# A path table computed one row per step, its column blocks as lanes with TensorE handing over the block edges

## The edit

A lane is now a block of 64 columns, 8 lanes for each of the two halves. A step (53 of them) computes one row of each block by one minimum and one scan; block b works two steps behind block b-1. The scan starts from the last value of the block before it in the same row: TensorE moves that column, one partition up, into a cell of PSUM for each lane (`edges`), and the scan reads its initial value there. There is no shuffle. Costs of the first 14 steps are placed by TensorE (`feed`, six of those steps between the edges of steps 4 to 8), the others are stored row by row and loaded in lanes of 65 columns, of which the first is a zero. ScalarE's copies are two per pair of steps instead of three per wave, and the signs one instruction instead of two. The rounding and remainder of the last three experts' weights moves from the table's stage into the FFN's. GpSimd builds other constant matrices.

```diff
-    FIRST = 5
-    OUTER = P // CB
-    CUTS = (FIRST, 8, 14, NS)
+    NK = 2 * NS - 1
+    SP = CB + 1
+    FED = 14
+    EARLY = 4
+    CUTS = (FED, 22, 36, NK)
...
-    VB = (5, 7)
-    DF = [1] + [(6, 4)[b % 2] for b in range(1, len(PAIRS))]
+    VB = 7
+    DF = [7] + [(6, 4)[b % 2] for b in range(1, len(PAIRS))]
+    EB = (1, 5)
     SUMB = 2
     HB = 2 * 32
+    LN = 2 * NB
+    FEEDS = {4: 8, 5: 10, 6: 11, 7: 12, 8: 13}
+    STEPS = {k: k - 8 for k in range(8, 14)} | {k: k // 2 - 1 for k in range(14, NK, 2)}
+    CODES = {12: 0, 15: 1, 17: 2, 20: 3} | {k: (k - 7) // 4 for k in range(23, NK, 4)}
+    SIGNS = {5: 0, 6: 1, 7: 2} | {w: (w - 3) // 2 for w in range(9, NS, 2)}
+    LEFTS = {14: 0, 16: 1, 19: 2, 22: 3} | {k: (k - 9) // 4 for k in range(25, NK, 4)}
+    WAYS = {15: 0, 17: 1, 18: 2, 19: 3, 21: 4, 22: 5, 25: 6, 26: 7} | {k: (k - 11) // 2 for k in range(27, NK, 2)}
...
-        DP = PT[0:HB, :, :, :].rearrange("p h c t -> p (h c t)")[:, 3 * SL:3 * SL + RW * W].rearrange("p (r n) -> p r n", r=RW)
-        WT = sb("WT", [P, RW + 1, 1 + W + CB])
-        MT = sb("MT", [P, RW, NM * CB])
-        WS, MM = WT[0:HB, :, :], MT[0:HB, :, :]
-
-        US, LS = (sb(n, [P, 2, 2 * CB], F16) for n in ("US", "LS"))
+        WT = sb("WT", [P, NK + 1, SP])
+        DP = PT[0:LN, :, :, :].rearrange("p h c t -> p (h c t)")[:, 3 * SL:3 * SL + NK * SP].rearrange("p (k n) -> p k n", n=SP)
+        MT = sb("MT", [P, NM, SP])
...
+        def fed(k):
+            a = k % 2 * SP
+            return PS[0:LN, (3, 0, 2, 3, 0, 2, 3)[k // 2], a:a + SP]
+        def lane_costs(h, k0, k1):
+            return bass.AP(ds.tensor, (h * (RF + SKEW) + k0 - SKEW) * SL + (NB - 1) * CB, [[2 * SL - CB, NB], [SL, k1 - k0], [1, CB]])
...
+            sp.wait_ge(d_fwd, 2)
+            sp.dma_start(ds[0, 0:32, :], DS[0:32, :]).then_inc(dst[0], 16)
+            sp.dma_start(ds[0, 32:RF, :], DS[32:RF, :]).then_inc(dst[0], 16)
+            sp.wait_ge(d_ok, 2)
+            sp.dma_start(ds[1, 0:32, :], DS[B0:B0 + 32, :]).then_inc(dst[1], 16)
+            sp.dma_start(ds[1, 32:RF, :], DS[B0 + 32:B0 + RF, :]).then_inc(dst[1], 16)
+            sp.wait_ge(dpre, 32)
             for w in range(len(CUTS) - 1):
-                c = slice(CUTS[w] * CB, CUTS[w + 1] * CB)
-                if w == 1:
-                    sp.wait_ge(dld[0], 16)
-                sp.dma_start(DP[:, :, c], ds[:, :, CB + c.start:CB + c.stop]).then_inc(dld[w], 16)
+                c = slice(CUTS[w], CUTS[w + 1])
+                for h in range(2):
+                    if w == 0:
+                        sp.wait_ge(dst[h], 32)
+                    sp.dma_start(DP[h * NB:(h + 1) * NB, c, 1:SP], lane_costs(h, c.start, c.stop)).then_inc(dld[w], 16)
...
+            G.memset(WT[:, :, :], BIG).then_inc(ws_ok, 1)
...
             out_T(1)
             gate(0)
+            act.wait_ge(ld_w13, 16)
+            for e in range(LOW_POOL, NE):
+                copy(W13H[:, e, :], W13[:, e, :]).then_inc(w_hi, 1)
             ffn_inputs(1)
...
-                nw = PAIRS[b][1] * CB
-                act.wait_ge(along_ok, b + 1)
+                w = 2 * b + PAIRS[b][1]
+                act.wait_ge(along_ok, w)
                 if b >= 2:
                     act.wait_ge(v_ps2, b - 1)
-                nc.scalar.activation(US[:, b % 2, 0:nw], PS[:, DF[b], 0:nw], ACT.Sign, bias=tiny[:, :]).then_inc(sign_ok, 1)
-                nc.scalar.activation(LS[:, b % 2, 0:nw], PS[:, DF[b], 2 * CB:2 * CB + nw], ACT.Sign, bias=level[:, :]).then_inc(left_ok, 1)
+                nc.scalar.activation(SG[:, b % 2, :], PS[:, DF[b], 0:4 * CB], ACT.Sign, bias=level[:, :]).then_inc(sign_ok, 1)
             def rows_up(w):
-                at, m = w * CB, w % NM * CB
-                if w + 1 < NS:
-                    act.wait_ge(row_ok, w + 1)
-                else:
-                    act.wait_ge(sum_ok, NS)
-                    act.wait_ge(cd_ps, 1)
-                copy(WT[HB:P, 0:RW, at + 1:at + 1 + CB], WS[:, 0:RW, at:at + CB])
-                if w >= NM:
-                    act.wait_ge(along_ok, (w - NM) // 2 + 1)
-                ins = copy(MT[HB:P, 0, m:m + CB], WS[:, 1, at:at + CB])
-                if w + 1 < NS:
-                    act.wait_ge(m1_ok, w + 1)
-                    ins = copy(WT[HB:P, RW, at:at + CB], MM[:, 1, m:m + CB])
-                ins.then_inc(up_ok, 1)
+                k0, k1 = 2 * w, min(2 * w + 2, NK)
+                act.wait_ge(sum_ok, k0 + 1)
+                copy(WT[32:32 + LN, k0 + 1:k1 + 1, 0:CB], WT[0:LN, k0:k1, 0:CB])
+                act.wait_ge(m1_ok, k1)
+                copy(WT[HB:HB + LN, k0 + 1:k1 + 1, 0:CB], MT[0:LN, k0 % NM:k0 % NM + k1 - k0, 1:SP]).then_inc(up_ok, 1)
             for w in range(NS):
                 if w == 1:
                     act.wait_ge(c_walk, 1)
+                if w in SIGNS:
...
             hidden(1)
+            for e in range(LOW_POOL, NE):
+                dve.wait_ge(w_hi, e - LOW_POOL + 1)
+                V.tensor_tensor(W13L[:, e, :], W13[:, e, :], W13H[:, e, :].bitcast(F32), ALU.subtract).then_inc(w_lo2, 1)
             second_sum(1)
             cost_rows(1)
...
             def wave(k):
-                at, m = k * CB, MM[:, :, k % NM * CB:(k % NM + 1) * CB]
-                if k < OUTER:
-                    dve.wait_ge(fed_ok, k + 1)
-                elif OUTER < k < FIRST:
-                    dve.wait_ge(fed_ok, k + 2)
+                if k >= NM:
+                    dve.wait_ge(up_ok, (k - NM) // 2 + 1)
+                V.tensor_tensor(MT[0:LN, k % NM, 1:SP], WT[0:LN, k, 1:SP], WT[0:LN, k, 0:CB], ALU.min).then_inc(m1_ok, 1)
+                if k < FED:
+                    dve.wait_ge(fed_ok, k // 2 + 1)
                 elif k in CUTS:
-                    if k == FIRST:
-                        dve.wait_ge(dpre, 16 * RW)
-                        for e in range(LOW_POOL, NE):
-                            dve.wait_ge(w_hi, e - LOW_POOL + 1)
-                            V.tensor_tensor(W13L[:, e, :], W13[:, e, :], W13H[:, e, :].bitcast(F32), ALU.subtract).then_inc(w_lo2, 1)
-                    dve.wait_ge(dld[CUTS.index(k)], 16)
-                if k >= NM:
-                    dve.wait_ge(along_ok, (k - NM) // 2 + 1)
-                for r in range(RW if k + 1 < NS else 1):
-                    ins = V.tensor_tensor(m[:, r, :], WS[:, r, at:at + CB], WS[:, r, at + 1:at + 1 + CB], ALU.min)
-                    if r == 0:
-                        step.link(ins)
-                    else:
-                        ins.then_inc(m1_ok, 1)
-                        dve.wait_ge(m1_ok, k + 1)
-                    if k == OUTER:
-                        dve.wait_ge(fed_ok, k + r + 1)
-                    cost = DP[:, r, at:at + CB] if k >= FIRST else fed(k, r)
-                    ins = V.tensor_tensor_scan(WS[:, r + 1, at + 1:at + 1 + CB], m[:, r, :], cost,
-                                               WS[:, r + 1, at:at + 1], ALU.min, ALU.add)
-                    if r < RW - 1 and k + 1 < NS:
-                        ins.then_inc(row_ok, 1)
-                        if k % 2 == 0 and k >= 4:
-                            last_left((k - 4) // 2)
-                        dve.wait_ge(row_ok, k + 1)
-                ins.then_inc(sum_ok, 1)
-                if k + 1 == NS:
-                    last_left((k - 4) // 2)
-                else:
+                    if k == FED:
+                        dve.wait_ge(ws_ok, 3)
+                    dve.wait_ge(dld[CUTS.index(k)], 32)
+                if k >= 2:
+                    dve.wait_ge(edge_ok, k - 1)
+                dve.wait_ge(m1_ok, k + 1)
+                V.tensor_tensor_scan(WT[0:LN, k + 1, :], MT[0:LN, k % NM, :], DP[0:LN, k, :] if k >= FED else fed(k),
+                                     WT[0:LN, 0, SP - 1:SP] if k < 2 else PS[0:LN, EB[k % 2], 0:1], ALU.min, ALU.add).then_inc(sum_ok, 1)
+                if k in LEFTS:
+                    last_left(LEFTS[k])
+                if k + 1 < NK:
                     dve.wait_ge(sum_ok, k + 1)
-                    step.link(V.stream_shuffle(WS[:, 0, at + CB + 1:at + 2 * CB + 1], WS[:, RW, at + 1:at + 1 + CB], down))
-
-            for k in range(NS):
+            for k in range(NK):
                 wave(k)
+            last_left(len(PAIRS) - 3)
...
+            def plain(k0):
+                mm(PS[0:HB, (3, 0, 2, 3, 0, 2, 3)[k0 // 2], 0:2 * SP], idle[:, 0:HB], idle[:, 0:2 * SP], stop=False, skip_group_check=True)
+            def feed(k, b0, b1):
+                for b in range(b0, min(b1, k // 2 + 1)):
+                    a = HB * (k - 2 * b) + b
+                    o = PS[0:HB, (3, 0, 2, 3, 0, 2, 3)[k // 2], k % 2 * SP + 1:(k % 2 + 1) * SP]
+                    ins = mm(o, FW[:, a:a + HB], DS[:, b * CB:(b + 1) * CB], start=False, skip_group_check=True)
                 return ins
+            def edges(k):
+                pe.wait_ge(sum_ok, k + 1)
+                if k + 2 < NK:
```

(170 more changed lines are left out.)

95 lines of the change are left out of this document (44 added, 51 removed).

## What the kernel has to compute

```python
def _dtw_cost(D):                       # D: 77 x 512 distances
    row0 = jnp.cumsum(D[0])
    def row_step(prev_row, d_row):
        first = d_row[0] + prev_row[0]
        def col_step(left, inp):
            d_ij, up, diag = inp
            r = d_ij + jnp.minimum(jnp.minimum(up, left), diag)
            return (r, r)
        _, rest = lax.scan(col_step, first, (d_row[1:], prev_row[1:], prev_row[:-1]))
        row = jnp.concatenate([first[None], rest])
        return (row, row)
    ...
def _backtrack(R, T1, T2):              # from the last cell to the first
    ...                                 # choice = argmin of diagonal, up, left
def _align_one(small, large):           # small: 77 x 128, large: 512 x 128
    D = _pairwise_euclidean(small, large)
    R = _dtw_cost(D)
    i_idx, j_idx, valid = _backtrack(R, T_small, T_large)
    contrib = small[i_idx] * valid[:, None]
    return jnp.zeros((T_large, d)).at[j_idx].add(contrib)
```

## Baseline

| | |
|---|---|
| time, median of 3 runs | 164.0 us (163.65 to 164.06) |
| profiled execution | 163.47 us, span 161.7 us |
| TensorE matmul busy | 122.0 us (75%) |
| VectorE busy | 102.5 us (63%) |
| ScalarE busy | 63.8 us (39%) |
| GpSimd busy | 38.2 us (24%) |

### One profiled run, no edit

How to read it: one execution, slowest core, us unless ns; L and a number is a source line. 1 busy time by engine, 2 the same in 40 slices (tenths; PEclk the granted TensorE clock), 3 DMA queues, 4 the chain that set the end, 5 groups by cost and what they waited for, 6 DMA issues and landing times.

```text
span 161.7 us, 2716 instructions; the slowest of 8 cores (160.2 to 161.7 us)
## 1 busy us (share of the span) xinstructions
PE 122.0 (75%) x894; PEld 94.3 (58%) x894; DVE 102.5 (63%) x421; ACT 63.8 (39%) x184; POOL 38.2 (24%) x97
## 2 busy tenths in 40 slices
PE   6979999999857797637576698984333369899992
PEld 1649889999546456324353366753121254789992
DVE  1774796125665374798899898853444454696653
ACT  3245446546405437735646765454000000422220
POOL 6728998797416100000000000000000001000000
PEclk9999999999999968955555555555555555999998
DMA  4099970000000000160000000000000000000001
GB/s 117 10 280 276 383 290 6 0 0 4 0 0 0 7 9 23 31 152 5 4 0 0 0 0 2 4 2 0 0 0 0 0 4 0 2 0 0 4 0 32
DMA packets 2246, 6.66 MB, mean 41 GB/s; under 512 B 334, under 2 KB 1464, under 8 KB 1976
## 3 DMA queue, kind: packets, MB, share of 16 engines
q1 hardware_dynamic: 2047, 6.18, 11.9%
q10 hardware_dynamic: 185, 0.31, 0.9%
HBM read 5.28 MB, written 1.21 MB: 40 GB/s over the span
## 4 chain that ended last, share of the span: by engine, by line
issue 51%; PE 33%; DVE 11%; ACT 2%; POOL 1%; POOLq 0%; DVEq 0%; ACTq 0%
PE PS L1065 28%; PE PS L1102 2%; DVE bst L693 1%; PE PS L1174 1%; POOL rstd L454 1%; DVE X L815 1%; DVE mv L696 1%; PE PS L1140 1%; DVE X L846 1%; DVE QN L762 1%; DVE PT L703 0%; DVE XTL L829 0%; POOLq L117 0%; DVE qss L761 0%; DVE HT L1002 0%
## 5 line engine op out<-in xcount | busy, mean ns | idle before, releaser
L454 POOL TENSOR_TENSOR rstd<-std,less_half 128x2 f32<-128x2 f32 x5 | 3.5, 697 | 89.0 <-DVE std L699 89.0
L1065 PE MATMUL PS<-WT,LESS 128*64 128x128 f32 (+1 forms) x80 | 14.1, 408 | 7.8 <-ACT WT L481 3.9
L1065 PE MATMUL PS<-hs,blk 128*128 128x1 f16 x39 | 7.3, 186 | 13.5 <-DVE hit L961 13.5
L961 DVE SCALAR_TENSOR_TENSOR hit<-JH,PS,FT 128x16 f32<-128x16 f32 x39 | 9.4, 241 | 12.0 <-PE PS L1065 12.0
L935 DVE TENSOR_TENSOR_SCAN WT<-MT,WT,PT 64x64 f32<-64x64 f32 x43 | 14.8, 343 | 1.5
L481 ACT ACTIVATE WT<-WT 64x128 f32<-64x128 f32 x27 | 8.4, 310 | 16.4 <-DVE WT L935 14.0
L1065 PEld LDWEIGHTS PS<-WT,LESS 128*64 128x64 f32 x80 | 9.3, 203 | 8.8 <-DVE WT L935 5.9
L1065 PE MATMUL PS<-idle 128*128 128x512 bf16 (+1 forms) x33 | 12.7, 479 | 2.0 <-POOL idle L344 1.5
L1065 PEld LDWEIGHTS PS<-hs,blk 128*128 128x128 f16 x39 | 4.1, 104 | 16.7 <-DVE hit L961 16.7
L926 DVE TENSOR_TENSOR MT<-WT 64x64 f32<-64x64 f32 x53 | 11.2, 212 | 1.8 <-PE PS L1065 0.5
L1065 PE MATMUL PS<-VX,PT 128*128 128x144 f32 x80 | 11.3, 286 | 0.0
(11 more groups left out here) (266 smaller groups left out, 324.2 us busy)
## 6 DMA issues: line engine op xcount, KB each, us to landing
MW<-in_moe_dram SPq DMA_DIRECT2D x1, 2048.0 KB, 13.2
MW<-in_moe_dram SPq DMA_DIRECT2D x1, 1028.0 KB, 15.3
cost_skewed<-W13L SPq DMA_DIRECT2D x2, 448.0 KB, 6.6
wi<-in_ffn_dram SPq DMA_DIRECT2D x1, 576.0 KB, 6.4
PT<-cost_skewed SPq DMA_DIRECT2D x1, 416.0 KB, 4.8
AR<-in_rest_dram SPq DMA_DIRECT2D x1, 258.0 KB, 4.8
X<-in_x_dram SPq DMA_DIRECT2D x2, 128.0 KB, 3.5
AF<-in_first_dram ACTq DMA_DIRECT2D x1, 243.5 KB, 4.7
```

The lines of the kernel that those rows point to most:

```text
L454: G.tensor_tensor(rstd[:, n, t0:t1], std[:, n, t0:t1], less_half[:, 0:t1 - t0], ALU.pow).then_inc(done, 1)
L961: V.scalar_tensor_tensor(hit[:, :, :], JH[:, :, :], came, bc(FT[:, i // RW:i // RW + NB, i % RW, i // RW].unsqueeze(2), [P, NB, 2]), ALU.i ...
L1065: return nc.tensor.matmul(o, l, r, start=start, stop=stop, **kw)
```

## Expected

The prediction took VectorE's chain to set the time while the table is computed (busy 7.20 of 8 us). Sum: 164.0 - 8.7 + 3.2 + 0.5 = 159.0 us, between 155.0 and 164.2.

## Timing with the edit

Run time went down by 0.81%.

The changed kernel takes 162.33 us (median of 20 runs) against 163.76 us of the kernel before (20 runs, same chip): ratio 0.9919, 95% interval 0.9892 to 0.9946, so it is faster by 0.8%, 1.3 to 1.4 us, where 5.0 us had been forecast. The profiled execution took 161.73 us, with a span of 159.9 us (before: 163.47 and 161.7 us).

What follows compares the result with a forecast made beforehand.

Steps and rivals of the forecast that it cites:

- a change of less than 2%: Whole kernel: the outcome the prediction called "same", chance 0.04, beside faster 0.83 and slower 0.13.
- The 26 shuffles and the three remainders of the experts' weights go: Table: 26 shuffles at 0.26 us, 6.8 us, and three remainders, 1.90 us, leave VectorE's chain; 8.7 us in all.
- Each row is one minimum and one scan at the old 0.63 us: Table: still 53 rows in the chain, each one minimum and one scan, 0.63 us as without a shuffle.
- TensorE's queue gives 3.2 us back: Table: in-order queue makes edges late in the last quarter and around fed steps 4 to 8; 3.2 us given back.
- Nothing changes ahead of the table: Stages before the table: the prediction gives no term and no size for them.
- The tail behind the last scan grows by 0.5 us: After the last scan: a longer tail of codes and transposes gives back 0.5 us.
- The strongest case for the other side: Table: TensorE bounds four-step groups at 4.2 instead of 3.28 us, 12 us over 13 groups; kernel 167 us; slower 0.13.

## Looking back

### Why the direction was right and the size wrong

The change made the kernel faster by 1.4 us, from 163.76 to 162.33 us (ratio 0.9919, 0.9892 to 0.9946). The forecast was 5.0 us, 159.0 us with a range of 155.0 to 164.2 us, and it had given a change of less than 2%, which is what came, a chance of 0.04. The main cause of the measured outcome is a gain of 4.9 us in the table, of which 2.7 us were lost again at the start of the kernel, far from the table: 2.1 us by a GpSimd fill that the change added, and 0.6 us where GpSimd's work was put in another order.

- **The 26 shuffles and the three remainders of the experts' weights go: 8.7 us off VectorE's chain.** Right in mechanism. There is no shuffle in the trace after, and the remainders now run between 54.4 and 56.6 us, where VectorE had stood idle for 2.27 us waiting for TensorE. They cost nothing there: from the product ahead of them to the first scan of the table it is 6.43 us, 6.37 us before. The table, from the first scan to the end of the last, went from 47.5 to 42.6 us, so 4.9 us are left of the 8.7.
- **Each row is one minimum and one scan at the old 0.63 us.** This step failed. A row takes 0.70 us: the scan starts 0.32 us after the minimum instead of 0.26, which over 53 rows is about 3.5 us. The cause is the extra wait, for the edge (the last value of the block before, which TensorE hands over), that stands between the minimum and the wait for the minimum. With that order turned round, the same waits and the same instructions gave 0.25 us, a row of 0.63 us, a table of 40.0 us, and a kernel at a ratio of 0.9764 (0.9669 to 0.9859) instead of 0.9919. With the initial value read from SBUF instead of PSUM (a kernel that leaves the hand-over out of its result) the row stayed at 0.70 us, so it is not the operand; with the extra waits moved ahead of the minimum it stayed at 0.69 us, so the wait costs about 0.06 us in either place, as long as it stands ahead of the one that ends last.
- **TensorE's queue gives 3.2 us back, because edges are late around the rows whose costs TensorE feeds and in the last quarter.** The mechanism showed in one of the two places, and the size was wrong. From 73 to 103 us no scan of the table is marked as waiting for an edge, although TensorE's matmul row is busy 7.86 of 8 us at a granted clock of 0.50 (1.2 GHz). Around the fed rows VectorE stood idle for 3.4 us (1.00, 0.85, 1.13 and 0.44 us); 1.4 us of it, the first and the last, were for a late edge. But the kernel before had 3.2 us of such waits in the same stage, so the net cost is 0.2 us. With the rows at the forecast 0.63 us (the order of the waits turned round) the waits come to 4.3 us, so even there the queue costs 1.1 us and not 3.2 us. That the sum for the table came out near the forecast is chance: a cost of 3.5 us that was not foreseen took the place of one of 3.2 us that did not come.
- **Nothing changes ahead of the table.** The prediction said nothing of GpSimd's part of the change and so put this term at nothing without a reason. This step failed too, and this is where the forecast lost most. The change initialises the whole table tile with one GpSimd fill of 128x3510 values, 3.02 us long, from 7.5 to 10.5 us, where GpSimd is idle in the kernel before (3.11 us, waiting for a transfer). But VectorE normalises the second half of the rows in that window, and with the fill running its two tensor_scalar instructions take 3.74 us instead of 0.60 us; every stage behind them starts later. The fill added to the kernel before, and nothing else, moved the first scan from 57.12 to 59.24 us and made that kernel slower by 2.2 us (165.39 against 163.12 us, ratio 1.0133, 1.0109 to 1.0157). In the changed kernel the first scan starts at 59.85 us. The 0.6 us more arise at 41 us of the span: the delay is 2.1 us up to the instruction that forms `std` for the next normalisation and 2.7 us behind it, because that instruction takes 0.78 instead of 0.17 us and ends when a GpSimd instruction on the experts' weights ends. This part is read from the traces and was not tried alone. Put behind the normalisation the fill stopped the next tensor_scalar instead (2.99 us), and the kernel gained 0.8 us only. Cut into nine pieces it let VectorE in on four of eight cores.

The Trainium skill, SBUF — State Buffer, section Who interferes with whom, says that tensor_scalar from SBUF to SBUF in a two-port mode and any GpSimd instruction exclude each other, that whichever comes first holds the pair of ports for its whole length and the other stops. The traces agree in what they show: VectorE's instructions end when the fill ends, in three kernels (3.42 to 3.75 us with the fill added to either kernel and, for the mask, 2.99 us). By that rule VectorE could have had its turn between any two of the nine pieces; on four of the eight cores it had none.

- **The tail behind the last scan grows by 0.5 us.** It did not. From the end of the last scan to the first step of the walk it is 5.3 us on the profiled core, 5.5 us before. From there to the end it is 52.2 instead of 51.6 us, which no experiment took apart.

The sum, then, in the profiled executions, on the slowest core of each: -4.9 us (table) + 2.7 us (start) - 0.2 us (tail) + 0.6 us (behind it) = -1.8 us, and the spans are 161.7 and 159.9 us. On six of the eight cores the table gained less, some 4.2 us, and the start lost more, some 3.0 us. The strongest case for the other side, a queue of TensorE that binds every four rows at 4.2 us, did not come: four rows took 3.0 us, with TensorE busy for nearly all of it. It was full, but it did not hold up the scans.

### What to carry to other kernels

Read a change's additions on idle engines against what the other engines do in that window: a GpSimd fill in an idle slot is not free when VectorE runs tensor_scalar there, and moving or cutting it may only change the victim. Look also at what stands ahead of the small instructions in GpSimd's own order of work. In a short chain that is repeated many times, put the wait that ends last first and those long met behind it; here the order alone was worth 0.06 us a row, 2.6 us of the table. Whether an in-order TensorE queue binds is seen in the waits of its consumer, and against the waits that were there before, not in the sum of its durations.

### What the runs showed of the hardware that was not expected

- An extra wait already met costs VectorE 0.06 us when it stands ahead of the wait that ends last, and nothing that can be seen when it stands behind it (0.32 and 0.25 us from minimum to scan). A second one costs some 0.03 us more (0.34 to 0.35 us).
- A scan that takes its initial value from PSUM starts and runs as fast as one with it in SBUF (0.34 to 0.35 us either way).
- Nine GpSimd fills of about 0.35 us in a row held a waiting VectorE instruction through all of them on four cores and on four not.
- While VectorE stood still at the start, TensorE had nothing to do from 7.5 to 10.7 us on the profiled core, and its granted clock is at 0.50 from 8 to 16 us, where it was 1.00 on the profiled core before. Three of the eight cores show this fall; on the other five the clock stayed at 1.00. It did not matter: with and without it, the first products of the keys start at 13.54 to 13.58 us and the first scan of the table at 59.83 to 59.95 us.
- Not every overlap of a GpSimd fill with tensor_scalar costs. A fill of 128x808 values (0.83 us, from 6.75 us) overlaps the pair that starts at 7.20 us in the kernel before, and the pair takes its 0.60 us. What sets the two fills apart was not tried.
- The granted clock can fall on single cores just where the costs are fed. In one execution of the kernel with the order of the waits turned round, core 5 was at 0.62 and 0.53 from 60 to 68 us while core 7 stayed at 1.00. Core 5: the stretch, its length, then PE, PEld, DVE, ACT and POOL busy, the clock, and the DMA share and GB/s:

```profile
64.00:68.00 4.00, 4.00 (x41) 4.00 (x40) 0.57 (x3) 1.04 (x5) 0.00 (x0) 0.53 0.23 52
```

On core 5 the 20 products of one feed took 2.11 us instead of 1.33, the scan behind them waited 2.87 us instead of 1.13, and its span is 159.0 against 156.5 us. With the fill in nine pieces two cores show the same fall, and they are the slowest (161.1 and 160.9 us). A single such core sets the kernel's time: in eight of the twenty executions of the changed kernel one or two cores took 161.8 to 162.7 us where the others took 159.0 to 160.5 us, which would fit; their traces were not kept.
